# Two attention passes in a new order of steps, with the second causal mask as a product of ones and zeros on the probabilities

**Profile.** One profiled execution on the slowest core, in us unless ns is written; L12 is line 12 of the kernel. 1 busy time (PEld: TensorE's weight loads), 2 busy tenths in 40 slices (PEclk: granted clock), 3 DMA queues, 4 the chain that ended last, 5 costly groups with the idle time before them and its releaser, 6 DMA issues.

```text
span 625.7 us, 11781 instructions
## 1 busy us (share of the span) xinstructions
PE 536.5 (86%) x4643; PEld 213.4 (34%) x4643; DVE 459.1 (73%) x1206; ACT 431.3 (69%) x497; POOL 219.9 (35%) x227
## 2 busy tenths in 40 slices
PE   4789899898989989898799898989989898989982
PEld 3612232232322323232233343433333343433472
DVE  3656687787878878787777868787777768785745
ACT  1099898888888889898686565756566565666820
POOL 4350423425142261421613425262614335261111
PEclk9799999999999999999899898999979798999997
DMA  8530210303012030210100101010100101010000
GB/s 260 186 110 26 94 43 12 125 1 128 9 53 83 2 135 1 77 60 1 39 1 1 39 1 40 18 39 18 39 1 22 35 18 39 18 39 18 1 18 21
DMA packets 30266, 29.27 MB, mean 47 GB/s; under 512 B 3168, under 2 KB 28928, under 8 KB 30080
## 3 DMA queue, kind: packets, MB, share of 16 engines
q1 hardware_dynamic: 30208, 28.47, 13.8%
HBM read 4.86 MB, written 2.10 MB: 11 GB/s over the span
## 4 chain that ended last, share of the span: by engine, by line
PE 45%; DVE 30%; ACT 10%; POOL 9%; issue 4%; DMA 1%; DVEq 0%; POOLq 0%; SPq 0%
PE o_bank L797 12%; ACT probs L674 9%; DVE scores L864 9%; PE aux_bank L713 6%; DVE post_normed L898 5%; PE scores L767 3%; PE aux_bank L728 3%; PE aux_bank L734 3%; PE aux_bank L737 3%; DVE folded L915 2%; PE scores L758 2%; PE scores L761 2%; PE aux_bank L731 2%; PE scores L774 2%; PE aux_bank L709 2%
## 5 line engine op out<-in xcount | busy, mean ns | idle before, releaser
L674 ACT ACTIVATE probs<-scores 128x1024 f32<-128x1024 f32 (+1 forms) x448 | 408.9, 969 | 158.1 <-DVE scores L864 145.1
L864 DVE TENSOR_TENSOR scores<-scores,pack_rest 128x256 f32<-128x256 f32 x384 | 158.5, 425 | 69.0 <-PE scores L761 40.5
L797 PE MATMUL o_bank<-probs,v_heads 128*32 128x512 f32 x1024 | 138.1, 612 | 0.0
L797 PE MATMUL o_bank<-probs,v_shared 128*32 128x512 f32 (+3 forms) x1024 | 95.7, 471 | 0.0
L761 PE MATMUL scores<-stack 32*128 32x256 f16 (+3 forms) x512 | 61.5, 299 | 12.8 <-ACT probs L674 12.5
L580 POOL TENSOR_TENSOR act_k<-relu_k 128x512 f32<-128x512 f32 x16 | 16.6, 1040 | 154.5 <-DVE relu_k L998 154.5
L767 PE MATMUL scores<-stack 32*128 32x384 f16 (+2 forms) x384 | 49.3, 348 | 3.9 <-ACT probs L674 3.3
L758 PE MATMUL scores<-stack 32*128 32x256 f16 (+2 forms) x384 | 39.7, 279 | 9.6 <-ACT probs L674 8.2
L548 POOL TENSOR_TENSOR parts<-folded,parts 128x512 f16<-128x512 f32 x38 | 44.0, 1159 | 3.0
L544 POOL CAST parts<-folded 128x512 f16<-128x512 f32 x38 | 24.6, 647 | 56.9 <-DVE folded L915 55.8
L898 DVE TENSOR_SCALAR post_normed<-residual,post_mean,post_rstd 128x128 f32<-128x128 f32 x64 | 36.5, 621 | 7.2 <-POOL post_rstd L566 7.2
(11 more groups left out here) (111 smaller groups left out, 767.7 us busy)
## 6 DMA issues: line engine op xcount, KB each, us to landing
stack<-parts SPq DMA_DIRECT2D x160, 128.0 KB, 2.1
out_dram<-residual SPq DMA_DIRECT2D x8, 256.0 KB, 2.3
pack_rest<-pack_rest_dram SPq DMA_DIRECT2D x1, 1806.0 KB, 7.5
pack_fold<-pack_fold_dram SPq DMA_DIRECT2D x1, 512.0 KB, 4.5
stack<-stack SPq DMA_DIRECT2D x8, 64.0 KB, 1.9
pack_first<-pack_first_dram SPq DMA_DIRECT2D x1, 272.0 KB, 2.7
residual<-x_dram SPq DMA_DIRECT2D x1, 256.0 KB, 3.1
mask<-mask_dram SPq DMA_DIRECT2D x1, 64.0 KB, 3.7
```

The source lines that it names most:

```text
L674: act.activation(dst, src, ACT.Exp, scale=scale / (LIFT * LIFT)).then_inc(exp_done, 1)
L797: last = pe.matmul(o_bank[32 * j:32 * j + 32, q0:S], v, probs[:, g % 4, j, col:col + S - q0], start=first, stop=final and kt == 3)
L864: dve.tensor_tensor(blocks, blocks, table_ap(table, 2), op).then_inc(diag_done, 1)
```

**Starting point.**

- median of three runs: 630.72 us (630.26 to 630.81)
- the profiled execution: time, span: 627.48 us, 625.7 us
- PE (matmul) busy: 536.5 us, 86%
- DVE (VectorE) busy: 459.1 us, 73%
- ACT (ScalarE) busy: 431.3 us, 69%
- POOL (GpSimd) busy: 219.9 us, 35%
- mean granted TensorE clock: 0.96 of full speed

**Task.**

```python
x = x + attn_a(layernorm(x))          # softmax(clip(q k^T * scale) * decay) v, then @ Wo
x = x + ffn(layernorm(x))             # sigmoid(xr @ W_r.T) * (relu(xk @ W_k.T)**2 @ W_v.T)
x = x + attn_b(layernorm(x))          # q, k = rope(...); scores = where(causal, -inf, q k^T / sqrt(8))
x = x + ffn(layernorm(x))             # xr = mu_r * x + (1 - mu_r) * x_prev, xk likewise
# decay[i, j] = exp(-1e-4 * |i - j|)
```

**Change tried.** In B the mask is no longer added to the scores. ScalarE takes the exponential of the raw scores, and VectorE multiplies the diagonal blocks of the probabilities with ones and zeros (`keep_causal`), one unit later; TensorE's products wait for that (`kept`). The mask matmuls are gone. In both passes the steps between the units stand in another order. Some are halved, so that two units carry them. Normalising moves from VectorE to GpSimd, as does half of the token mixing in A. In A, VectorE instead of ScalarE empties the transposes. The variance is taken by one `bn_aggr` for each tile. At the start, weight products get PSUM banks of their own and ScalarE empties them, less is loaded ahead of the first scores, and x comes in three parts. At the end, the check of bounds runs under the last job, and the last batch is finished and stored in halves.

```diff
     if kind_of(n) == "A":
-        steps = [(0, "pre_xt"), (1, "q"), (2, "k")]
-        if post:
-            steps += [(4, "wo")]
+        steps = [(0, "pre_xt", BOTH), *in_halves(1, "q")]
         if nxt == "B":
-            steps += [(5, "q_swapped")]
-        steps += [(6, "norms")]
-        if post:
-            steps += [(8, "post_xt")]
-        steps += [(9, "v")]
-        if post:
-            steps += [(11, "ffn_k"), (12, "ffn_r"), (14, "ffn_v")]
-        return steps
+            steps += [(3, "q_swapped", BOTH)]
+        return steps + [(4, "wo", BOTH), *in_halves(5, "v"), *in_halves(7, "k"), (9, "norms", BOTH),
+                        (10, "post_xt", BOTH), *in_halves(12, "ffn_k"), (14, "ffn_r", BOTH), (15, "ffn_v", BOTH)]
...
             for n in range(JOBS):
                 nxt = next_kind(n)
+                if n and n + 2 < JOBS:
+                    next_inputs(n)
                 if nxt == "A":
-                    for v, name in ((QM, "q"), (QP, "q"), (KP, "k"), (KM, "k")):
-                        round_part(pool, v, n + 1, (aux_emptied, copied(n, name)))
-                        rest_part(pool, v, n + 1)
-                elif nxt == "B":
-                    shared_key(n + 1)
+                    split(n, QM, "q")
+                    split(n, QP, "q")
+                elif nxt:
                     roped_query(n + 1)
                 if n:
                     root("post", n)
-                if nxt:
+                    ln_normalise(pool, "post", (n - 1) % B, n)
+                if nxt == "A":
+                    split(n, KP, "k")
+                    split(n, KM, "k")
+                    if n:
+                        scale_previous(pool, n, 0)
+                        scale_previous(pool, n, 1)
                     square(n + 1)
+                elif nxt:
+                    shared_key(n + 1)
+                    if n < B:
+                        square(n + 1)
                 if n:
                     act_square(n)
-                if n + 2 < JOBS:
-                    root("pre", n + 3)
+                if nxt and n >= B:
+                    square(n + 1)
+                if n == 0:
+                    next_inputs(n)
                 if n:
                     add_gated(n)
...
-                if is_touched(n, u):
-                    act.wait_ge(diag_done, touched(n, u, pair))
-                else:
-                    act.wait_ge(scores_done, c + 1)
+                act.wait_ge(diag_done if kind_of(n) == "A" else scores_done, c + 1)
...
                     last = pe.matmul(slot[:, i * S:i * S + S - kt * P], stacks[KP][buf][rows, 0, kt * P:(kt + 1) * P],
-                                     stacks[QM][buf][rows, quad, kt * P:S], start=True, stop=kt < 2)
+                                     stacks[QM][buf][rows, quad, kt * P:S], start=True, stop=True)
                 if kt == 2:
                     for i, rows in groups:
-                        pe.matmul(slot[:, i * S + 256:i * S + 384], stacks[KP][buf][rows, 0, 3 * P:S],
-                                  stacks[QM][buf][rows, quad, 3 * P:S], start=False, stop=False)
-                    for i, rows in groups:
-                        pe.matmul(slot[:, i * S:i * S + P], mask[:, 0, :], mask[:, 1, :], start=False, stop=False)
-                        last = pe.matmul(slot[:, i * S + 256:i * S + 384], mask[:, 0, :], mask[:, 1, :],
-                                         start=False, stop=True)
+                        last = pe.matmul(slot[:, i * S + 256:i * S + 384], stacks[KP][buf][rows, 0, 3 * P:S],
+                                         stacks[QM][buf][rows, quad, 3 * P:S], start=True, stop=True)
                 last.then_inc(scores_done, 1)
...
-                pe.wait_ge(exp_done, 2 * g + 2)
+                if kind == "A":
+                    pe.wait_ge(exp_done, 2 * g + 2)
+                else:
+                    pe.wait_ge(kept, 2 * (g - unit_base(B)) + 2)
...
             pe.wait_ge(loaded["first"], 16)
             pe.wait_ge(w_summed, 1)
-            pe.transpose(aux[:, 0:P], w_sum[:], ident).then_inc(aux_filled, 1)
-            claim(1)
-            pe.matmul(aux[0:LAT, 0:P], w["w_down"], w_sum_t[:], start=True, stop=True).then_inc(aux_filled, 1)
-            for k, name in enumerate(AUX_PROLOGUE):
-                if k > 2:
-                    keep_warm(4)
-                if name in ("pre_xt", "q", "k", "v"):
-                    step(-1, name)
-                elif name in ("w_kk", "w_vv"):
-                    claim(k)
-                    pe.wait_ge(up_loaded, 16)
-                    pe.matmul(aux[:, 0:P], w_lat_t[:], w_up[:, UP_K if name == "w_kk" else UP_V, :],
-                              start=True, stop=True).then_inc(aux_filled, 1)
-            pe.wait_ge(tables_loaded, 32)
-            pe.wait_ge(loaded["rest"], 16)
-            pe.wait_ge(mu_ready, 3)
-            pe.wait_ge(stacked[QM][0], 16 * TERMS)
-            keep_warm(16)
+            pe.transpose(first_banks[0][:, 0:P], w_sum[:], ident).then_inc(w_made, 1)
+            pe.wait_ge(w_taken, 1)
+            pe.matmul(first_banks[1][0:LAT, 0:P], w["w_down"], w_sum_t[:], start=True, stop=True).then_inc(w_made, 1)
+            pe.wait_ge(w_taken, 2)
+            pe.wait_ge(up_loaded, 16)
+            for i, up in ((2, UP_K), (3, UP_V)):
+                pe.matmul(first_banks[i][:, 0:P], w_lat_t[:], w_up[:, up, :], start=True, stop=True).then_inc(w_made, 1)
+            step(-1, "pre_xt")
+            keep_warm(2)
+            step(-1, "q")
+            xs = ln["pre"]["xt"]
+            pe.wait_ge(w_taken, 3)
+            pe.matmul(o_bank[:], w_kk[:], xs[:, 1:1 + S], start=True, stop=True).then_inc(first_k, 1)
+            pe.wait_ge(w_taken, 4)
+            for t in range(TILES):
+                last = pe.matmul(first_banks[5][:, t * P:(t + 1) * P], xs[:, 1 + t * P:1 + (t + 1) * P], w_vv[:],
+                                 start=True, stop=True)
+            last.then_inc(first_v, 1)
+            keep_warm(20)
...
+            def keep_causal(n, u, pair):
+
+                g = unit_base(n) + u
+                at, repeats = ((g % 4) * 4 + 2 * pair) * S, (2, 2) if u % 3 == 2 else (2,)
+                steps = ((S, 2), (2 * P, 2))[:len(repeats)]
+                blocks = flat_ap(probs, at, *steps, (1, P))
+                dve.wait_ge(exp_done, 2 * g + pair + 1)
+                dve.tensor_tensor(blocks, blocks, table_ap("keep_causal", *repeats), ALU.mult).then_inc(kept, 1)
+
+            def keep_last(n, u, pair):
+
+                if u:
+                    keep_causal(n, u - 1, pair)
+                elif n > B:
+                    keep_causal(n - 1, UNITS["B"] - 1, pair)
+
...
+                for t in range(TILES):
+                    last = dve.bn_aggr(t_["moments"][:, t, :], t_["stats"][:, t, :])
+                last.then_inc(s_["moments"], 1)
+                dve.wait_ge(s_["moments"], count)
+                dve.tensor_scalar(t_["var_eps"][:], t_["moments"][:, :, 1], EPS, None, ALU.add).then_inc(s_["var"], 1)
...
             def job_b(n):
-                nxt, pre = next_kind(n), n + 2 < JOBS
+                nxt, pre, final = next_kind(n), n + 2 < JOBS, n == JOBS - 1
                 for u in range(UNITS["B"]):
-                    diagonal(n, u, 0)
+                    keep_last(n, u, 0)
+                    if u == 0 and pre:
+                        pre_sums(n)
                     if u == 2:
-                        scale_o(n - 1, 1)
                         turn_o(n - 1)
                     if u == 4:
-                        add_attention(n)
+                        post_sums(n)
                     if u == 5 and nxt:
-                        rope_sin(n)
-                    if u == 6:
-                        read_norms(n)
-                    if u == 7 and nxt:
-                        place_v(n)
+                        rope_k_cos(n)
+                        rope_k_sin(n)
                     if u == 8:
-                        scale_o(n, 0)
-                    if u == 9:
-                        mix(n, 1, 0)
-                        mix(n, 1, 1)
-                    if u == 10:
-                        relu(n)
-                    if u == 11 and pre:
-                        ln_normalise("pre", (n + 2) % B, n + 3)
-                    diagonal(n, u, 1)
+                        copy_turned(n, "post")
+                        scale_previous(dve, n, 0)
+                        mix(n, 0)
+                    if final and u > 7:
+                        bound(u - 8)
+                    keep_last(n, u, 1)
+                    if u == 0 and pre:
+                        ln_variance("pre", n + 3)
                     if u == 1:
                         take_o(n - 1, 1)
+                        scale_o(n - 1, 1)
                         if nxt:
                             rope_cos(n)
                     if u == 2 and nxt:
-                        rope_k(n)
+                        rope_sin(n)
```

(148 more changed lines are left out.)

434 lines of the change are left out of this document (225 added, 209 removed).

**Predicted.** TensorE's order of work was taken to set the second pass's pace, with ScalarE and TensorE nearly full in the first. Sum: 630.7 - 38 (second pass) - 14 (first pass) - 10 (start) - 6 (tail) = 562.7 us; predicted 563, range 543 to 588.

**After the run.** Faster: a run takes 4.9% less time than it did.

The changed kernel took 600.75 us in the median of four runs (596.24 to 601.69), the kernel before 630.7 us: a ratio of 0.951, 95% interval 0.946 to 0.956. The profiled execution has a span of 599.2 us, against 625.7 us.

A forecast was written before the change was run, and what follows sets the result against it.

The forecast's parts named there:

- the move of the normalising: Second pass: normalising leaves VectorE for GpSimd and gives back about as much as the new mask products add, +6 us a batch.
- the chief gain: Second pass: mask matmuls go and the mask moves behind the exponential; a batch takes 29.5 us instead of 34.3, -38 us over eight.
- The first half: Second pass: TensorE's order of work sets the pace; removing mask matmuls saves an estimated 4 to 5 us a batch.
- The second half: Second pass: VectorE's eight double-size mask products, 0.75 us each, add 6 us a batch; normalising leaving for GpSimd offsets them.
- The strongest other way: Second pass: VectorE falls behind, probability products wait for masks; 36 us a batch, about 645 us; slower given 0.05.
- The first pass: First pass: two ScalarE copies go, VectorE's work gets lighter and finer cut; 2 us a batch, -14 us.
- The start: Before the first scores at 30.37 us: warming matmuls wait for tables no longer needed there; about -10 us.
- The tail: Kernel's end: the bound check, 4.65 us, moves under the last batch; with the split store about -6 us.

**Why the prediction was right in its direction and wrong in its size.**

**The main cause.** The kernel became faster because of the new order of steps and the move of the normalising, and in spite of the new mask. With the new order and the mask added to the scores as before, it took 575.8 us, 55 us less than the 630.6 us of the kernel before. The mask as a product on the probabilities then gave 25 us back (600.75 us). In the old order, too, the new mask alone made it slower, 638.6 us. The forecast was 563 us in a range of 543 to 588, with the mask as the chief gain: faster was right, the reason was not; in the second pass the right direction was luck. The sum put the new order of the second pass at nothing, and the move of the normalising only as a set-off to VectorE's new work; together they were worth 5.6 us a job there (34.71 to 29.10 us).

**The step that failed.** The prediction said that TensorE's order of work sets the pace in the second pass, so that leaving out the mask matmuls and the mask ahead of the exponentials saves 38 us, and that VectorE's extra products (+6 us a job) are paid by the normalising that leaves it. The first half was near the mark: in the new order, leaving out the old mask altogether was worth 26.7 us (575.8 to 549.1 us), 3.45 us a job of the 4.8 us forecast. The second half failed. The products cost 51.7 us (549.1 to 600.75 us). They bring 16.3 us of work to each job (61.3 + 44.5 us in 6.5 jobs), where the mask adds had brought 6.8 us; the prediction had reckoned with 6.9 us for those that stay and 6 us for the new ones, and the excess goes with instructions of GpSimd that they met (below). The normalising that was to pay for the new ones had taken VectorE 3.7 us a job (five jobs of 2.6 us and four of 1.1 us), not about 6 us; the rows named for that term hold no normalising, but these do (kernel before, 400 to 580 us, by shape):

```profile
L898 DVE TENSOR_SCALAR post_normed<-residual,post_mean,post_rstd 128x128 f32<-128x128 f32 x20 | 12.8, 701 | 3.9 <-POOL post_rstd L566 3.9
...
L898 DVE TENSOR_SCALAR pre_normed<-residual,pre_mean,pre_rstd 128x128 f32<-128x128 f32 x16 | 4.5, 342 | 4.5 <-POOL pre_rstd L566 4.5
```

VectorE's work in a job, forecast to stay about as it was (25.6 us), rose to 29.8 us, 94% of a job of 31.85 us (20.1 us with the mask added in the new order), and TensorE waited for it (47.3 and 33.5 us of waits in 208 us). The pace had passed from TensorE to VectorE. An engine counted at 74% in the kernel before was given more work while the job was to become shorter: 25.6 us of work in the 29.5 us that were forecast would have been 87% already.

**The strongest other way.** That VectorE, in order, falls behind and the probability products wait for the masks was named, with 36 us a job and 645 us. Its mechanism is what happened. In the old order the mask on the probabilities gave 35.77 us a job and 638.6 us; in the new order the other gains more than covered it.

**What brought the gain.** With the mask added in the new order, putting the normalising of the second pass back on VectorE took the kernel from 575.8 to 603.4 us, so half of the 55 us, 27.6 us, is the normalising. How it costs that is read from the traces: VectorE was not full (75%), but four tiles in a row stood between two mask adds and the exponentials waited for VectorE, 74.8 us in six and a half jobs against 46.9 us with GpSimd normalising. TensorE, too, waited for a copy behind those tiles, some 1.75 us once in each job, and its granted clock was 0.91 in those jobs against 1.00. The same 1641 matmuls of six jobs then took 183.74 us instead of 169.59 us, 2.4 us a job of the 4.1 us by which the jobs differ; how much of that reached the time is not shown, as no run changed the clock alone. The prediction counted the normalising only as work off VectorE, not as a stop in the way of the exponentials and of TensorE. The rest stands in that run with VectorE normalising: its profiled span of 602.0 us is 23.7 us under the 625.7 us of before, 5.8 us of it at the start, 5.2 in the first pass, 8.0 in the second and 4.6 in the tail. These were read from the stages, not parted by further runs.

**The first pass.** Forecast 2 us a job, measured 0.5 (37.48 to 36.97 us). VectorE's share fell from 81% to 73% and two copies left ScalarE, but exponentials still waited for VectorE (31.4 us in the stretch of some 204 us, 23.4 us before). TensorE was 91% busy. None of the runs changed the first pass by itself, so what holds it at 36.97 us stays open.

**The start.** Forecast -10 us. The first scores did come 10 us earlier, at 20.32 instead of 30.30 us, but the first half job ended only 5.8 us earlier (44.83 instead of 50.65 us). The second unit's scores waited until 23.45 us for the stacks that are issued last: twelve DMA issues took 7.81 us on one queue. In the kernel before, the second unit's scores followed the first without a wait for the stacks (31.21 us).

**The tail.** Forecast -6 us, measured -2.2 us. The idle 4.65 us of the chain before were put down to the bound check, but for the first 2 us of them TensorE was still at work: its last matmuls ended at 615.91 us and the check held the gate until 617.91 us, so 2.0 us were to be had. And in the changed kernel the tail's warming and FFN matmuls ran slower: the pair of the FFN's key matmuls took 2.05 us, 1.10 us before.

**GpSimd's part in the long products.** Mask products of one width took very different times in the changed kernel's second pass: 0.610 us in the mean for 256 elements, 0.888 us for 512, up to 1.765 us. With none of GpSimd's instructions beside them, the 13 of 256 elements took 0.382 to 0.417 us and the 12 of 512 took 0.671 to 0.679 us, so the forecast of 0.43 and 0.75 us was near the mark for an undisturbed product. Of the 156 products in six and a half jobs, 45 took longer than 0.43 or 0.69 us. Every one of these started while GpSimd ran an instruction of 512 elements with two inputs (squares, sums, roundings), and ended 0.28 to 0.55 us after that instruction's end. The 40 products that met nothing but GpSimd's normalising took 0.427 and 0.686 us at most; there it was GpSimd's own instruction that was the longer, up to 1.77 us a tile, against 0.881 us at most for the same instruction with the mask added to the scores in the new order. Rows of the changed kernel show the first, the second, and two products with nothing beside them (start us, us):

```profile
380.36 1.21 POOL L594 TENSOR_TENSOR squares<-folded 64x512 bf16<-64x512 f32 x1
380.60 1.26 DVE L949 TENSOR_TENSOR probs<-probs,pack_rest 128x256 f32<-128x256 f32 x1
...
365.46 1.76 POOL L500 TENSOR_SCALAR post_normed<-residual,post_moments,post_rstd 128x128 f32<-128x128 f32 x1
365.36 1.29 DVE L949 TENSOR_TENSOR probs<-probs,pack_rest 128x512 f32<-128x512 f32 x2
...
375.45 1.27 DVE L949 TENSOR_TENSOR probs<-probs,pack_rest 128x512 f32<-128x512 f32 x2
```

At 0.412 and 0.674 us each (the medians of the undisturbed ones) the products would take 12.0 us of a job instead of 16.3 us: by this estimate 4.3 us a job, more than the whole overrun of the products over the forecast 12.9 us, goes with GpSimd's wide instructions. With GpSimd's normalising cut to one column the products stayed as long (0.634 us), which fits: they had not waited for it. The mask add of 256 elements, which reads one of its inputs in PSUM, took 0.422 us in the mean with GpSimd at 69%. The Trainium skill, page "SBUF — State Buffer", section "Who interferes with whom", says that a VectorE instruction with two inputs in SBUF contends with GpSimd instructions that read SBUF, and one with at most one such input does not, outside certain fast modes; the trace agrees with it, by the 1.765 us against the even 0.422 us. No run took GpSimd's wide instructions out of the products' way, so what that would gain the whole kernel is not shown.

**What to carry to other kernels.**

Taking work from the fullest engine pays only until the next one is full: add up what each engine has in the shortened stage, not in the stage as it was, before work goes to an engine at 74%. In an engine that works in order, a long run of steps between two links of the chain costs more than its share of busy time shows; moving it to an idle engine was worth 27.6 us here. A mean that is longer than the shortest time of the same shape asks which instruction of another engine stands beside the long ones. And when a change bundles two things, time each alone: here one of them hid 25 us of the other's gain.

**What the runs showed of the hardware.**

- GpSimd's normalising of a 128x128 tile took 0.80 us in the median where VectorE's mask read PSUM, and 0.83 and 1.15 us in the mean beside mask products in SBUF; VectorE's had taken 0.342 us at its best group mean. Cut to one column it took 0.36 us at the shortest, but 0.493 and 0.668 us in the mean, with single ones up to 1.67 us.
- A mask product of 256 elements with both inputs in SBUF took 0.38 to 0.42 us with nothing on GpSimd, and about 1.26 us when it started just behind a GpSimd square of 1.21 us.
- TensorE's mean granted clock in the second pass was 1.00 of full speed (2.4 GHz) with the mask added or left out and GpSimd normalising, where TensorE was 94 to 97% busy, and 0.89, so partly at the lower level, in the two slowest second passes with the mask on the probabilities, at 78 to 80%. The busy share alone does not tell: with GpSimd normalising one column it was 1.00 at 80%, and with the mask added and VectorE normalising 0.91 at 92%, where TensorE sat idle for some 1.75 us once in each job. In the changed kernel's tail, after TensorE had waited 2.05 us for the normalised tiles, a stretch of 3.8 us ran at 0.50 (1.2 GHz); the same matmuls before had run at 1.00.
- Each of the twelve DMAs of 128 KB at the start held SyncE's queue for 0.589 to 0.675 us before the next could be issued.
